# A Flamingo block on one core: the third pair of distance blocks read in two parts, packing split around the router, bias row and queries of the attention made sooner

## What was changed

- Pair 2 of the distance blocks is read like pair 3: first the 14 rows that the wave wants first, then the rest, and the rest of both pairs goes behind the first part of pair 3.
- The packing matmuls are made in two parts, 3 tiles before the second half's transposes and 4 behind the router's matmuls and the second hidden group; the copies of the packed rows into `X` stand behind the router's chain of VectorE.
- ScalarE runs the first gelus ahead of the router's exponential.
- The attention's bias row is multiplied out before the queries and added before them. VectorE makes the queries of the first two sequences first, then of the next six; ScalarE makes those of the last eight.
- Matmuls that only keep TensorE busy (`warm`) are added before the attention (2 and 6) and cut after it (12, 3, 4 to 5, 1, 3).

The diff without declarations:

```diff
@@ -359,9 +362,9 @@
                 eng.wait_ge(in_d[t // LAG], 16)
-            for k in range(2):
-                if t == LAG * (NBLK - 2 + k) + QF:
-                    eng.wait_ge(in_dl[k], 16)
+            for k in range(4, NBLK):
+                if t == LAG * k + QF:
+                    eng.wait_ge(in_dl[k - 4], 16)
@@ -411,15 +414,14 @@
-            def read(kk):
+            def read(kk, q0=0, q1=NQ):
                 sp.wait_ge(pool_init, 2 * RP + 1)
                     sp.wait_ge(d_wr[n % DRING], 32 * (n // DRING + 1))
-                for q0, q1 in ((0, NQ),) if kk < 3 else ((0, QF), (QF, NQ)):
-                    for k in (2 * kk, 2 * kk + 1):
-                        w = min(SW, NK - BR * k + 1)
-                        sp.dma_start(Rv[k::NBLK, 1 + LAG * k + q0:1 + LAG * k + q1, 0:w],
-                                     DR[kk, :, q0:q1, SW * (k % 2):SW * (k % 2) + w]).then_inc(in_dl[k % 2] if q0 else in_d[k], 16)
+                for k in (2 * kk, 2 * kk + 1):
+                    w = min(SW, NK - BR * k + 1)
+                    sp.dma_start(Rv[k::NBLK, 1 + LAG * k + q0:1 + LAG * k + q1, 0:w],
+                                 DR[kk, :, q0:q1, SW * (k % 2):SW * (k % 2) + w]).then_inc(in_dl[k - 4] if q0 else in_d[k], 16)
@@ -430,8 +432,10 @@
                 if n >= 5 and n % 4 == 1:
-                    read(n // 4 - 1)
-            read(3)
+                    read(n // 4 - 1, 0, NQ if n < 13 else QF)
+            read(3, 0, QF)
+            read(2, QF, NQ)
+            read(3, QF, NQ)
             sp.dma_start(small[:], small_h).then_inc(in_small, 16)
@@ -713,6 +717,17 @@
+            def into_packed(a):
+                for j in tiles(3, a):
+                    t0 = 128 * j // PACK
+                    bank, at = (4, j) if a == 0 else (5, j - SPLIT[1])
+                    for i in range(t0, t0 + 2):
+                        c = PACK + 128 * j - PACK * i
+                        got = pe.matmul(PS[:, bank, 128 * at:128 * at + 128], pack[:, c:c + 128], X[:, i, :],
+                                        start=(i == t0), stop=(i == t0 + 1))
+                got.then_inc(x_pk, 1)
@@ -720,18 +735,10 @@
                     pe.wait_ge(in_pack, 16)
-                    pe.wait_ge(x_up, 2)
-                    for j in range(PT):
-                        t0 = 128 * j // PACK
-                        bank, at = (4, j) if j < SPLIT[1] else (1, j - SPLIT[1])
-                        for i in range(t0, t0 + 2):
-                            c = PACK + 128 * j - PACK * i
-                            got = pe.matmul(PS[:, bank, 128 * at:128 * at + 128], pack[:, c:c + 128], X[:, i, :],
-                                            start=(i == t0), stop=(i == t0 + 1))
-                    got.then_inc(x_pk, 1)
+                    pe.wait_ge(x_up, 1)
+                    into_packed(0)
             last.then_inc(lg_ps, 1)
             pe.wait_ge(in_w1, 32)
-            pe.wait_ge(x_got, 2)
             hidden_a(0)
@@ -741,6 +748,10 @@
                     hidden_a(i + 1)
+                if i == 0:
+                    pe.wait_ge(x_up, 2)
+                    pe.wait_ge(lg_cp, 1)
+                    into_packed(1)
                 if i >= 2:
@@ -764,21 +775,29 @@
+            pe.matmul(PS[:, 3, 0:128], C("ones")[0:1, :], bo[:], start=True, stop=True).then_inc(bo_ps, 1)
             for t in range(2):
                 transposes(3, t)
+                if t == 1:
+                    warm(2, 0)
                 pe.wait_ge(ht_sb, 5 + t)
                     pe.matmul(PS[:, 4, 0:336], S("wq"), HTf[:, 0:336], start=True, stop=True)
+                    warm(6, 0)
                 if t == 1:
                     pe.matmul(PS[:, 5, 0:448], S("wq"), HTf[:, 448:896], start=True, stop=True).then_inc(q_ps, 1)
+            pe.matmul(PS[:, 6, :], C("zero")[0:1, :], C("ones")[0:1, 0:1].to_broadcast([1, 512]), start=True, stop=True)
+            pe.wait_ge(x_up, 3)
             pe.wait_ge(q_sb, 1)
 ...
             def scores(n, u):
+                if first(n) and u == 1:
+                    pe.wait_ge(q_sb, 2)
                 if first(n) and u == NT // 2:
-                    pe.wait_ge(q_sb, 2)
+                    pe.wait_ge(q_sb2, 1)
                 if u or not first(n):
@@ -795,8 +814,6 @@
                 pe.wait_ge(a_os, N + 1)
-                if first(n) and u == 0:
-                    pe.wait_ge(x_up, 3)
                 if u or not first(n):
@@ -821,11 +838,6 @@
                 scores(n, 1)
-                if first(n):
-                    pe.matmul(PS[:, 6, :], C("zero")[0:1, :], C("ones")[0:1, 0:1].to_broadcast([1, 512]), start=True,
-                              stop=True)
-                    pe.matmul(PS[:, 7, 0:128], C("ones")[0:1, :], bo[:], start=True, stop=True).then_inc(bo_ps, 1)
                 for u in range(NT):
@@ -855,17 +867,17 @@
                     chunk(n)
-            warm(12, 6)
+            warm(5, 6)
             for b in (*range(0, NB, 2), *range(1, NB, 2)):
                 if b == 1:
-                    warm(3, 6)
+                    warm(1, 6)
                 if b < 2:
 ...
             last.then_inc(a_tps, 1)
-            warm(4, 6)
+            warm(3, 6)
             for a in range(2):
@@ -1044,9 +1056,10 @@
                            ACT.Copy).then_inc(lg_rd, 1)
-            act.wait_ge(r_exp, 1)
-            act.activation(ta, lg, ACT.Exp).then_inc(r_exp, 1)
             for i in range(2 * NE):
+                if i == 1:
+                    act.wait_ge(r_exp, 1)
+                    act.activation(ta, lg, ACT.Exp).then_inc(r_exp, 1)
                 for a in range(2):
@@ -1060,6 +1073,12 @@
                 copy_ht(3, a, 1.0)
+            act.wait_ge(bq_sc, 1)
+            act.wait_ge(q_ps, 2)
+            for h in range(4):
+                last = act.activation(qbd[:, 8:16, h, :], PS[:, 5, 0:448].rearrange("p (b q) -> p b q", q=NQ),
+                                      ACT.Identity, bias=bqs[:, h:h + 1], scale=C("sel")[:, h:h + 1])
+            last.then_inc(q_sb2, 1)
             act.wait_ge(live_ok, 1)
@@ -1253,11 +1272,6 @@
                 layernorm(2, a)
-            dve.wait_ge(ln_out, 4)
-            dve.wait_ge(x_pk, 1)
-            dve.tensor_copy(X[:, 0:SPLIT[1], :], grouped(4, 0)).then_inc(x_got, 1)
-            dve.tensor_copy(X[:, SPLIT[1]:PT, :], grouped(1, 1)).then_inc(x_got, 1)
-            dve.wait_ge(x_got, 2)
@@ -1296,6 +1310,11 @@
             dve.tensor_scalar(cf, cf, tg[:, 2:3], None, ALU.mult).then_inc(r_max, 1)
+            dve.wait_ge(ln_out, 4)
+            dve.wait_ge(x_pk, 2)
+            dve.tensor_copy(X[:, 0:SPLIT[1], :], grouped(4, 0)).then_inc(x_got, 1)
+            dve.tensor_copy(X[:, SPLIT[1]:PT, :], grouped(5, 1)).then_inc(x_got, 1)
+            dve.wait_ge(x_got, 2)
             dve.wait_ge(r_max, 1)
@@ -1330,12 +1349,17 @@
-            for i in range(2):
-                dve.wait_ge(q_ps, i + 1)
-                q = PS[:, 4 + i, 0:448].rearrange("p (b q) -> p b q", b=8)
+            dve.wait_ge(ln_out, 6)
+            dve.wait_ge(bo_ps, 1)
+            dve.scalar_tensor_tensor(X[:, 0:PT, :], PS[:, 3:4, 0:128].to_broadcast([128, PT, 128]), tg[:, 1:2], X[:, 0:PT, :],
+                                     ALU.mult, ALU.add).then_inc(x_up, 1)
+            dve.tensor_scalar(bqs[:], C("sel"), S("bq"), None, ALU.mult).then_inc(bq_sc, 1)
+            dve.wait_ge(q_ps, 1)
+            for lo, hi in ((0, 2), (2, 8)):
                 for h in range(4):
-                    last = dve.tensor_scalar(qbd[:, 8 * i:8 * i + 8, h, :], q, S("bq"), C("sel")[:, h:h + 1],
-                                             ALU.add, ALU.mult)
+                    last = dve.tensor_scalar(qbd[:, lo:hi, h, :],
+                                             PS[:, 4, NQ * lo:NQ * hi].rearrange("p (b q) -> p b q", q=NQ),
+                                             S("bq"), C("sel")[:, h:h + 1], ALU.add, ALU.mult)
                 last.then_inc(q_sb, 1)
@@ -1372,11 +1396,6 @@
                 dve.tensor_reduce(mrun[0:112, u], S2, AX, ALU.max).then_inc(a_max, 1)
-                if u == 0:
-                    dve.wait_ge(bo_ps, 1)
-                    dve.scalar_tensor_tensor(X[:, 0:PT, :], PS[:, 7:8, 0:128].to_broadcast([128, PT, 128]), tg[:, 1:2], X[:, 0:PT, :],
-                                             ALU.mult, ALU.add).then_inc(x_up, 1)
                 if u > 2:
```

More of the change, by code:

```diff
@@ L267, in flamingo @@
         in_d = [sem(f"in_dist{k}") for k in range(NBLK)]
-        in_dl = [sem(f"in_dist_late{k}") for k in range(2)]
+        in_dl = [sem(f"in_dist_late{k}") for k in range(4)]
         w_min = sem("wave_min")
@@ L312, in flamingo @@
         q_sb = sem("query_blocks")
+        q_sb2 = sem("query_blocks2")
+        bq_sc = sem("query_bias_scaled")
+        bqs = sb("bqs", [128, 4])
         cap_ok = sem("mask_cap")
```

## The program it belongs to

```python
x = x + tanh(g_xattn[0]) * align(ctx, _layernorm(x))          # dynamic time warping
x = x + tanh(g_ffn[0])   * experts0(_layernorm(x))            # softmax router, 8 experts, best one, gelu
x = x + tanh(g_xattn[1]) * attention(_layernorm(x), ctx)      # 16 heads, 1500 keys, mask
x = x + tanh(g_ffn[1])   * experts1(_layernorm(x))            # grouped top-2 router, silu gate

def align_one(small, large):                                  # small 56x128, large 1500x128
    D = pairwise_euclidean(small, large)
    R[i, j] = D[i, j] + min(R[i-1, j], R[i, j-1], R[i-1, j-1])
    i_idx, j_idx, valid = backtrack(R)                        # cheapest path from the end
    return zeros.at[j_idx].add(small[i_idx] * valid)
```

## The kernel as it stood

| | before |
|---|---|
| time, median of 3 runs | 492.55 us |
| profiled execution: time, span | 493.33 us, 490.7 us |
| PE busy, share of the span | 400.1 us, 82% |
| DVE busy | 316.6 us, 65% |
| ACT busy | 211.9 us, 43% |
| POOL busy | 91.3 us, 19% |
| chain that ended last, by engine | PE 53%; DVE 16%; ACT 11%; DMA 11%; issue 7% |
| DMA `dist` written, share of that chain | 6% |
| DMA `R` read from `dist`, share of that chain | 4% |

### Its profile

The page is one execution under the profiler, slowest core; times in us unless marked ns, Lnnn a source line. Parts: engine busy times, 40 slices in busy tenths (PEclk is TensorE's granted clock), DMA queues, the critical chain, the costliest instruction groups (busy, mean ns, idle before and its releaser), DMA issues.

```text
span 490.7 us, 7368 instructions
## 1 busy us (share of the span) xinstructions
PE 400.1 (82%) x2601; PEld 261.2 (53%) x2601; DVE 316.6 (65%) x844; ACT 211.9 (43%) x382; POOL 91.3 (19%) x161
## 2 busy tenths in 40 slices
PE   1999674688888696659999899955798678999996
PEld 0344232455555264315995677743676545666665
DVE  4554375689889699993944327658988165855444
ACT  2587363567767421201913434330578524222221
POOL 4700022233333222220000000002666100000000
PEclk9999795555555555555899899985799989999999
DMA  7999898943330033320049000000000000000001
GB/s 249 377 369 301 188 213 166 213 158 130 131 129 4 16 132 128 132 98 0 1 136 343 3 1 0 1 0 2 0 3 2 3 3 0 0 2 1 1 0 37
DMA packets 28204, 45.08 MB, mean 92 GB/s; under 512 B 3203, under 2 KB 25460, under 8 KB 27780
## 3 DMA queue, kind: packets, MB, share of 16 engines
q1 hardware_dynamic: 28164, 44.57, 28.9%
HBM read 38.69 MB, written 5.88 MB: 91 GB/s over the span
## 4 chain that ended last, share of the span: by engine, by line
PE 53%; DVE 16%; ACT 11%; DMA 11%; issue 7%; SPq 1%; POOL 0%; ACTq 0%; DVEq 0%
PE PS L702 10%; DMA dist<-CA 6%; PE PS L712 5%; DVE mrow L1215 5%; PE PS L674 5%; PE PS L891 4%; PE PS L893 4%; DMA R<-dist 4%; PE PS L567 3%; PE PS L845 3%; DVE mrow L1219 3%; PE PS L580 3%; PE PS L582 3%; ACT CA L1077 3%; PE PS L583 2%
## 5 line engine op out<-in xcount | busy, mean ns | idle before, releaser
L567 PEld LDWEIGHTS PS<-R,cst 128*128 128x128 f32 x138 | 37.6, 309 | 42.6 <-issue 39.8
L484 POOL TENSOR_TENSOR diff<-R 128x188 f32<-128x188 f32 x70 | 34.8, 497 | 106.7 <-DVE PS L1179 106.7
L1186 DVE TENSOR_TENSOR_SCAN R<-PS,R 128x188 f32<-128x188 f32 x70 | 42.3, 605 | 17.8 <-ACT R L941 13.6
L498 POOL TENSOR_TENSOR CA<-CA,mrun 112x2000 f32<-112x2000 f32 x8 | 28.2, 3530 | 133.6 <-DVE mrun L1374 133.6
L1289 DVE SCALAR_TENSOR_TENSOR X<-PS,sm,X 128x128 f32<-128x128 f32 x112 | 31.9, 345 | 32.1 <-PE PS L702 30.8
L567 PE MATMUL PS<-R,cst 128*128 128x1 f32 x138 | 33.3, 310 | 21.9 <-ACT R L941 20.2
L1112 ACT ACTIVATE CA<-PS 128x448 f32<-128x448 f32 x32 | 17.4, 543 | 51.7 <-PE PS L893 48.5
L1426 DVE TENSOR_TENSOR CA<-CA,PS 128x448 f32<-128x448 f32 x32 | 19.7, 621 | 25.2 <-ACT CA L1112 11.4
L1165 DVE TENSOR_SCALAR CA<-PS,st 128x376 f32<-128x376 f32 x32 | 19.4, 609 | 25.7 <-PE PS L558 22.5
L551 PE MATMUL PS<-CA,cst 128*64 128x376 f32 x128 | 29.1, 537 | 6.8 <-ACT CA L928 6.1
L702 PEld LDWEIGHTS PS<-CA 128*128 128x128 f32 x224 | 28.3, 198 | 7.9 <-issue 4.5
(11 more groups left out here) (200 smaller groups left out, 808.5 us busy)
## 6 DMA issues: line engine op xcount, KB each, us to landing
VM<-in_ctxT SPq DMA_DIRECT2D x9, 752.0 KB, 10.7
CA<-in_ctx SPq DMA_DIRECT2D x1, 6000.0 KB
R<-in_ctx SPq DMA_DIRECT2D x1, 6000.0 KB
dist<-CA SPq DMA_DIRECT2D x32, 165.4 KB
R<-dist SPq DMA_DIRECT2D x6, 661.5 KB, 9.8
VM<-in_ctxT SPq DMA_DIRECT2D x4, 744.0 KB, 11.2
CA<-in_ctxT SPq DMA_DIRECT2D x3, 752.0 KB, 11.6
CA<-in_w SPq DMA_DIRECT2D x2, 1024.0 KB, 8.3
```

The costliest lines, as they stand in the source:

```text
L484: pool.tensor_tensor(slot(diff[:, (t - 1) // 2 % 3], t - 1), Rv[:, t - 1, 1:SW], Rv[:, t - 1, 0:BR], ALU.subtract).then_inc(v_g, 1)
L498: pool.tensor_tensor(sS[0:112, u % 3], sS[0:112, u % 3], top[:, :, None].to_broadcast([112, 16, KC]), ALU.subtract).then_inc(a_sub, 1)
L567: pe.matmul(PS[:, 7, t:t + 1], C("shift"), Rv[:, t, BR:BR + 1], start=True, stop=True).then_inc(w_shift, 1)
L1186: dve.tensor_tensor_scan(Rv[:, t, 1:SW], slot(best, t), Rv[:, t, 1:SW], Rv[:, t, 0:1], ALU.min, ALU.add).then_inc(w_row, 1)
```

## A guess before measuring

A serial chain, no engine, was taken to bound the places that change. Terms 5.5 + 3 + 4 + 1 = 13.5 us off 492.55 us gave 479.1, put at 479.5 us, range 474.5 to 485.5.

## Timing with the edit

The kernel now needs 2.7% less time.

| | before | after |
|---|---|---|
| time, median | 491.87 us | 477.22 us |
| lowest and highest | 490.47, 514.78 us | 474.84, 481.06 us |
| ratio after / before, 95% interval | | 0.9732 [0.9695, 0.977] |
| profiled execution: time, span | 493.33, 490.7 us | 481.06, 478.5 us |

The ratio is worth 13.2 us of 491.87 us (11.3 to 15.0 us), and leaves out one disturbed run of before, the 514.78 us. The profiled execution of after is the slowest of its four runs, so its trace shows 12.2 us of gain, less than the medians do.

What follows compares the result with a forecast made beforehand.

Steps and rivals of the forecast that it cites:

- Waves: Distance-block reads: three quarters of pair 2's read moved behind the last write, step 12 by about 81 us; gain 5.5 us.
- Router: Router and first experts: 16 of the 28 packing matmuls put where TensorE idled, so the experts start 3 us sooner.
- Attention: First attention rounds: first queries need less VectorE time and the bias row no longer parts the rounds; gain 4 us.
- Behind attention: After attention: seven of the twelve warming matmuls (3.51 us) go and half of that shows; gain 1 us.
- The strongest way to slower: Last experts: fewer warming matmuls leave TensorE at half clock, adding 24 us, about 503 us; slower had chance 0.03.

## Review

### Why the prediction was right, and where its reasons were not

The time, its direction and its size came as forecast: 479.5 us was predicted, 477.22 us measured. The main cause of the outcome is the order of the reads of the distance blocks: with pair 2 read whole again the kernel took 485.1 us, 0.9886 of the kernel before instead of 0.9732, and the wave's step 12, the first that needs pair 3, moved from 82.62 to 88.41 us.

**Waves, predicted 5.5 us, measured 6.2 us: right in mechanism.** The prediction said that the last write waits in the queue behind pair 2's 1.3 MB, and that three quarters of these, put behind it, bring its landing forward by about 6 us. It landed 3.72 us after its issue instead of 9.49 us. With the second part of that read issued at once and not behind, steps 8 to 11 of the wave ran freely, and step 12 waited 6.93 us and scanned at 88.28 us. The Trainium skill, page "DMA: Bandwidth & Descriptors", section "Queues, rings and completion order", says that each DMA engine consumes the descriptors of a ring in the order of the ring; by that rule, the trace agrees, a write of 0.17 MB lands late if 1.3 MB were asked for ahead of it. The 2.0 MB that SyncE asked for right behind pair 3's first part did not hold that part up: it landed 3.03 us after its issue, against 3.16 us before with 1.0 MB behind it. The last write itself had none of this behind it, as SyncE issues these reads only when it has landed (79.21 us). The wave itself was ready by about 81 us, as the prediction had it; only the margin of half a microsecond that it took off the queue's 6 us was not needed.

**Router, predicted 3 us, measured 3.33 us: right in size, only half right in the reason.** The prediction put the gain down to 16 of the 28 packing matmuls falling into time in which TensorE idled, and to the second transposes no longer waiting; it named the first gelus' wait for the exponential and a table load too. What it did not see is that the gelus, moved ahead of the exponential, close that idle time themselves. With the packing whole again and only the gelus ahead the stage took 65.03 us, with the packing split and the exponential first 65.88 us, with both 65.54 us, and 68.87 us before. So each part brings 3.0 to 3.8 us by itself; together they bring no more than one, and the second half of the packing, 1.78 us of TensorE ahead of the first output group, now costs more than the 1.34 us that the split saves at the transposes. A term was also missing: 1.75 of the 3.33 us are the clock. Before, TensorE idled for 1.93 us there, and the 12 matmuls behind it took 2.68 us; in the changed kernel and with either part put back there is no idle time, and they take 1.50, 1.60 and 1.50 us.

**Attention, predicted 4 us, measured 3.52 us in this trace and 2.9 us at the median of five kernels with the same attention: the step that failed.** The prediction gave all 4 us to the queries, made in smaller pieces, and to the bias row, which no longer parts the first two rounds. It passed over the 8 keep-busy matmuls added in front. The first transposes start 4.25 us sooner behind the experts' add, 23.53 us instead of 27.78 us. With the keep-busy matmuls left out and the rest of the change kept they start after 25.62 us, so 2.09 us are those matmuls' and 2.16 us the queries' and the bias row's. By their place, 0.46 us of these are the queries', at VectorE's first minimum, which caps the first round's scores (15.99 us before, 15.53 us without keep-busy matmuls), and 1.70 us are the bias row's, between that minimum and the transposes (11.79 us before, 10.09 us in the changed kernel with and without the keep-busy matmuls). Of the bias row only the wait was ever dear: before, its add stood behind two zeroing and two bias matmuls on a slow TensorE, and the second minimum came 7.55 us behind the first. With the add put back between the rounds, but its matmul already made, that distance is 5.48 us and the transposes start no later, as they wait for the first round's subtraction on GpSimd (3.53 us) and exponential (1.87 us).

How the gain of the whole stage divides stays open. Without the keep-busy matmuls the stage takes 72.14 us of the 72.38 us before, so that queries and bias row would bring 0.24 us; with them it takes 68.86 to 70.98 us. But these are single executions, and in the one without them the clock came back late, 32.9 us behind the experts' add, which also happened once, after 32.7 us, in six kernels with the matmuls. By the ratios of whole kernels, 0.9764 without them and 0.9732 with them, they are worth 1.6 us, and the two intervals overlap. The kernel was not run with the queries put back alone.

**Behind attention, predicted 1 us, measured 0.70 us.** The trimmed keep-busy matmuls let the first transposes start sooner, but these ran at half clock:

```profile
383.33 1.78 PE L526 MATMUL PS<-weigh 128*128 128x384 bf16 x5 [2.89 <-issue]
...
384.90 1.70 PE L876 MATMUL PS<-cst,R 112*64 112x112 f32 x8
```

The 8 transposes took 0.93 us before. In six further kernels with the same code the stage took 8.33 to 9.79 us, so 0.5 to 1.9 us is what the one stage of before allows one to say; the trimming was not run by itself.

**The strongest way to slower did not come.** It had fewer keep-busy matmuls leave TensorE at half clock when the last experts start. The granted clock was 0.97 from 388.46 to 400.09 us and 1.00 from there on, and their stage took 87.73 us against 87.65 us.

**Not foreseen: the stage of the path sums.** It has the same code and took 28.89 us before and 30.37 us after, which hides 1.48 us of the gain in the trace. In six further kernels it took 26.45 to 28.84 us. The sum of the other terms at their usual sizes, 6.2 + 3.3 + 2.9 + 1.1 us, is 13.5 us, as predicted, and close to the 13.2 us of the ratio. That the sums agree so well is in part luck: waves and router came out 1.0 us above their terms, the attention 1.1 us below its own.

### What to carry to other kernels

A transfer that the chain waits for should find nothing large ahead of it in its queue that is wanted only later: split the large one, and above all issue its rest behind. When two parts of a change fill the same idle time, expect the gain of one, and try each alone, for the second may cost. Cost each wait of TensorE with the clock that it leaves behind: here the clock gave 1.75 of the router's 3.33 us, and matmuls that only keep TensorE busy 2.09 of the 4.25 us by which the attention's first transposes start sooner.

### What the runs showed of the hardware

The time at which TensorE's clock came back to 2.4 GHz scattered between kernels with the same instructions up to there, although TensorE was as busy in each. After the waves the granted clock is 0.50; in the changed kernel it was still that with TensorE busy in all of this stretch, 15 us behind the first gather matmul (stretch, us, busy PE, PEld, DVE, ACT, POOL, PEclk, DMA share, GB/s):

```profile
228.00:230.00 2.00, 2.00 (x9) 0.88 (x10) 1.95 (x3) 1.82 (x3) 0.00 (x0) 0.50 0.00 0
230.00:232.00 2.00, 2.00 (x24) 2.00 (x22) 1.95 (x3) 1.92 (x2) 0.00 (x0) 0.50 0.00 0
```

In the kernel with the router's exponential put back ahead of the gelus it rose about 6 us behind that matmul:

```profile
222.00:224.00 2.00, 2.00 (x6) 0.72 (x5) 0.53 (x1) 0.53 (x1) 0.00 (x0) 0.87 0.00 0
```

The two stages were 30.37 and 26.45 us long. That is 3.92 us, where the four times of the changed kernel spread over 6.22 us (474.84 to 481.06 us); that the one makes most of the other is not shown, as only one of the four has a trace.

High clock was also lost again within a few us. The two zeroing matmuls ahead of the attention took 1.12 us in all six kernels with the keep-busy matmuls, against 1.92 us before. The first scores, some 0.5 us of idle time later, took 1.12 us in three of these kernels and 1.90 to 2.02 us in the other three, in which the clock had fallen again: with pair 2 read whole the granted clock was 1.00 for the zeroing matmuls and 0.50 by the last of the scores.

A change of ScalarE's table cost its load and no more. From the timeline of ScalarE in the changed kernel:

```profile
263.17 0.25 ACT L1062 ACTIVATE sm<-sm 128x56 f32<-128x56 f32 x1
263.44 1.28 ACT L1068 ACT_TABLE_LOAD   x1
264.73 1.16 ACT L1068 ACTIVATE CA<-PS,small 128x448 f32<-128x448 f32 x2
```

The gelu starts 1.31 us behind the end of the exponential. The Trainium skill, page "ScalarE: Activation LUTs", section "What ACT_TABLE_LOAD costs", has 1.28 us for the load and another 1.38 us for a drain; the load agrees, and the drain does not show here.
